# 64-expert layer: one stage with transposed hidden values, expert weights multiplied on GpSimd

## The edit

The three stages become one, `routed_ffn`, which goes through the tokens in 4 groups of 512. In it gate and up have 128 hidden values (two experts) on the partitions and 512 tokens along the free axis, so a chunk of hidden values is already the stationary operand of its four down matmuls, and there are no transposes of hidden values and no copies of them. There are 33 chunks in a group, 132 in all; down of a chunk comes 11 chunks after its gate and up. Now the expert weights run along the partitions: they are transposed, stored to DRAM, and read back by one DMA a chunk into 128x512 (256 KB), each of the two experts' rows repeated on 64 partitions, into a ring of 6 buffers. GpSimd, not VectorE, multiplies by them. The normalisation and the choice of experts of a group are spread over the chunks of the group before it, in nine pieces; those of the first group come ahead of its first chunk and beside its first nine. The program of the stage has no loop: all 132 chunks are written out.

```diff
--- before.py
+++ after.py
@@ -1492,84 +1492,287 @@
     return link
-def grouped_gate(nc, layer, aT, wT, gate_bias, lower, combine):
...
+def routed_ffn(nc, layer, x, zT, w, consts, scratch):
     E, GR = 64, 8
     EG = E // GR
+    GB = 4
+    GROUPS = NB // GB
+    CH = E // 2 + 1
+    N = GROUPS * CH
+    LAG = 11
+    RING, CRING, SRING = 13, 6, 3
+    WEIGH = LAG - 2
     with ExitStack() as ctx:
...
+        gate = m.sb("gate", [P, SRING, 512])
+        h = m.sb("h", [P, RING, 512])
+        share = m.sb("share", [P, CRING, 512])
+        Gp = [m.ps(f"gate_ps{i}") for i in range(2)]
+        Up = [m.ps(f"up_ps{i}") for i in range(2)]
+        Y = [m.ps(f"y{i}") for i in range(2)]
+        Z, L = m.ps("Z"), m.ps("L")
...
+        def at(n):
+
+            return divmod(n, CH)
+
+        def weighed(n):
+
+            g, c = at(n)
+            return g * (CH - 1) + min(c, CH - 1)
+
+        def part(i):
+            return slice(i * P, (i + 1) * P)
+
+        def group_at(n, c):
+
+            if n < 0:
+                return None
+            g, k = at(n)
+            return g + 1 if k == c and g + 1 < GROUPS else None
+
+        @block.gpsimd
+        def _(pool):
+            def root(g):
+                pool.wait_ge(spread_ready, g + 1)
+                nc.gpsimd.tensor_tensor(rstd[:, :], spread[:, :], consts["mhalf"][:, 0:GB],
+                                        ALU.pow).then_inc(rstd_ready, 1)
+
+            root(0)
+            for n in range(N + WEIGH):
+                if n >= WEIGH:
+                    i = n - WEIGH
+                    g, c = at(i)
+                    if c < CH - 1:
+                        slot = weighed(i)
+                        pool.wait_ge(landed[slot % CRING], 16 * (slot // CRING + 1))
+                        pool.wait_ge(product_ready, i + 1)
+                        nc.gpsimd.tensor_tensor(h[:, i % RING, :], h[:, i % RING, :], share[:, slot % CRING, :],
+                                                ALU.mult).then_inc(h_ready, 1)
+                if (g := group_at(n, 11)) is not None:
+                    root(g)
+
+        @block.sync
+        def _(sp):
+            for g in range(GROUPS):
+                sp.wait_ge(turnedw_ready, g + 1)
+                sp.dma_start(scratch[:, g * 512:(g + 1) * 512], turnedw[:, :]).then_inc(stored, 16)
+                sp.wait_ge(stored, 16 * (g + 1))
+                for c in range(CH - 1):
+                    i = g * (CH - 1) + c
+                    wait(sp, h_ready, i - CRING + 1)
+                    rows = bass.AP(tensor=scratch.tensor, offset=scratch.offset + 2 * c * NB * P + g * 512,
+                                   ap=[[NB * P, 2], [0, E], [1, 512]])
+                    sp.dma_start(share[:, i % CRING, :], rows).then_inc(landed[i % CRING], 16)
+
         @block.tensor
         def _(pe):
+            def turn_z(g):
+                pe.wait_ge(z_ready, GB * (g + 1))
+                for j in range(GB):
+                    last = nc.tensor.transpose(Z[:, part(j)], z[:, j, :], consts["ident"][:, :])
+                last.then_inc(zT_full, 1)
+
+            def logits(g):
+                pe.wait_ge(zT_ready, g + 1)
+                wait(pe, turnedw_ready, g)
+                for j in range(GB):
+                    last = nc.tensor.matmul(L[:, j * E:(j + 1) * E], zT[:, part(g * GB + j)], w["gw"],
+                                            start=True, stop=True)
+                last.then_inc(logit_full, 1)
+
+            def turn_weights(g):
+                pe.wait_ge(combine_ready, g + 1)
+                for j in range(GB):
+                    last = nc.tensor.transpose(L[0:E, part(j)], combine[:, j, :], consts["ident"][:, :])
+                last.then_inc(turnedw_full, 1)
+
+            turn_z(0)
+            logits(0)
+            for n in range(N + LAG):
+                if n < N:
+                    g, c = at(n)
+                    src, cols = zT[:, g * 512:(g + 1) * 512], part(c)
+                    if c == 0:
+                        pe.wait_ge(zT_ready, g + 1)
+                    wait(pe, gate_ready, n - 1)
+                    nc.tensor.matmul(Gp[n % 2][:, :], w["gate"][:, cols], src, start=True, stop=True).then_inc(gate_full, 1)
+                    wait(pe, product_ready, n - 1)
+                    nc.tensor.matmul(Up[n % 2][:, :], w["up"][:, cols], src, start=True, stop=True).then_inc(up_full, 1)
+                if n == LAG - 2:
+                    turn_weights(0)
+                if n >= LAG:
+                    g, c = at(n - LAG)
+                    if c == 0:
+                        wait(pe, out_ready, g - 1)
+                    if c < CH - 1:
+                        pe.wait_ge(h_ready, weighed(n - LAG) + 1)
+                    else:
+                        pe.wait_ge(product_ready, n - LAG + 1)
+                    for j in range(GB):
+                        last = nc.tensor.matmul(Y[g % 2][:, part(j)], h[:, (n - LAG) % RING, part(j)], w["down"][:, part(c)],
+                                                start=(c == 0 and j == 0), stop=(c == CH - 1 and j == GB - 1))
+                    last.then_inc(down_done, 1)
+                if (g := group_at(n, 14)) is not None:
+                    turn_z(g)
+                if (g := group_at(n, 16)) is not None:
+                    logits(g)
+                if (g := group_at(n, 31)) is not None:
+                    turn_weights(g)
 
         @block.scalar
         def _(act):
+            def take_z(g):
+                act.wait_ge(zT_full, g + 1)
+                nc.scalar.copy(zT[:, g * 512:(g + 1) * 512], Z[:, :]).then_inc(zT_ready, 1)
+
+            def score(g):
+                act.wait_ge(logit_full, g + 1)
+                wait(act, combine_ready, g)
+                nc.scalar.activation(scores[:, :, :], L[:, 0:GB * E].rearrange("p (b e) -> p b e", e=E),
+                                     ACT.Sigmoid).then_inc(scores_ready, 1)
+
+            def take_weights(g):
+                act.wait_ge(turnedw_full, g + 1)
+                wait(act, stored, 16 * g)
+                nc.scalar.copy(turnedw[:, :], L[0:E, :]).then_inc(turnedw_ready, 1)
+
+            take_z(0)
+            score(0)
+            for n in range(N):
+                act.wait_ge(gate_full, n + 1)
+                wait(act, product_ready, n - SRING + 1)
+                nc.scalar.activation(gate[:, n % SRING, :], Gp[n % 2][:, :], ACT.Silu).then_inc(gate_ready, 1)
+                if n == LAG - 2:
+                    take_weights(0)
+                if (g := group_at(n, 14)) is not None:
+                    take_z(g)
+                if (g := group_at(n, 16)) is not None:
+                    score(g)
+                if (g := group_at(n, 31)) is not None:
+                    take_weights(g)
 
         @block.vector
         def _(dve):
             v = nc.vector
+            link = chain(dve, own)
+
+            def statistics(g):
+                for j in range(GB):
+                    v.bn_stats(stats[:, j, :], x[:, g * GB + j, :]).then_inc(stats_ready, 1)
+                for j in range(GB):
+                    dve.wait_ge(stats_ready, g * GB + j + 1)
+                    v.bn_aggr(mv[:, j, :], stats[:, j, :]).then_inc(mv_ready, 1)
+                dve.wait_ge(mv_ready, GB * (g + 1))
+                wait(dve, rstd_ready, g)
+                v.tensor_scalar(spread[:, :], mv[:, :, 1], LN_EPS, None, ALU.add).then_inc(spread_ready, 1)
+
+            def scaled(g):
+                dve.wait_ge(rstd_ready, g + 1)
+                wait(dve, zT_full, g)
+                for j in range(GB):
+                    v.tensor_scalar(z[:, j, :], x[:, g * GB + j, :], mv[:, j, 0:1], rstd[:, j:j + 1],
+                                    ALU.subtract, ALU.mult).then_inc(z_ready, 1)
+
...
+            def choose(g, piece):
+
+                if piece == 0:
+                    dve.wait_ge(scores_ready, g + 1)
+                    link(v.tensor_tensor(biased[:, :, :], scores[:, :, :],
+                                         w["gb"].unsqueeze(1).to_broadcast([P, GB, E]), ALU.add))
+                    link(v.tensor_reduce(top[:, :], by_group[0], AX.X, ALU.max))
+                    link(v.tensor_tensor(by_group[1], by_group[0], spread_to[0], ALU.is_equal))
...
+                if piece == 8:
+                    link(v.tensor_scalar(total[:, :], total[:, :], 2.5, None, ALU.mult))
+                    wait(dve, turnedw_full, g)
+                    v.tensor_tensor(combine[:, :, :], a[:, :, :], total[:, :].unsqueeze(2).to_broadcast([P, GB, E]),
+                                    ALU.mult).then_inc(combine_ready, 1)
+
+            statistics(0)
+            scaled(0)
+            for n in range(N + LAG + 1):
+                if n < N:
+                    dve.wait_ge(gate_ready, n + 1)
+                    dve.wait_ge(up_full, n + 1)
+                    wait(dve, down_done, n - RING + 1)
```

(94 more changed lines are left out.)

## What the kernel has to compute

```python
x = x + _L1_ffn_ref(_layernorm(x, axis=-1), gate_w, gate_bias, We_gate, We_up, We_down, Ws_gate, Ws_up, Ws_down)

E, F, K, G, TG, SCALE = 64, 64, 8, 8, 4, 2.5
def _gate(x, gate_w, gate_bias):
    scores = jax.nn.sigmoid(x @ gate_w.T)
    sc = scores + gate_bias[None, :]
    group_scores = jax.lax.top_k(sc.reshape(T, G, E // G), 2)[0].sum(-1)
    _, gidx = jax.lax.top_k(group_scores, TG)
    ...
    masked = jnp.where(smask > 0, sc, -jnp.inf)
    _, tidx = jax.lax.top_k(masked, K)
    tw = jnp.take_along_axis(scores, tidx, axis=1)
    tw = tw / (tw.sum(-1, keepdims=True) + 1e-20)
    return (tidx, tw * SCALE)
...
def body(acc, ws):
    wg, wu, wdn, cw = ws
    hmid = jax.nn.silu(x @ wg) * (x @ wu)
    return (acc + cw[:, None] * (hmid @ wdn), None)
...
shared = jax.nn.silu(x @ Ws_gate) * (x @ Ws_up) @ Ws_down
return y + shared
```

## The kernel as it stood

| what | value |
|---|---|
| median of 3 runs | 3425.56 us (3424.86 to 3426.16) |
| profiled execution, its time and its span | 3429.53 us, 3427.7 us |
| busy share of the span | TensorE 87%, VectorE 63%, ScalarE 39%, GpSimd 24% |
| this layer, from the first statistic of its normalisation to its last addition to x | 1141.99 to 1598.2 us |
| its last normalisation and first logits | about 1150 us |
| its gate and up matmuls, 128x512 | 512 records, 0.60 us mean |
| its down matmuls, its transposes | 1056 and 528 records of 128x128 |
| VectorE gate times up, 128x512 | 0.688 us mean, 128 times |
| VectorE times expert weights, 128x512 | 0.692 us mean, 128 times |
| ScalarE Silu, 128x512 | 0.598 us mean |
| loads of weights, 704 KB and 2244.5 KB | 4.2 us and 8.9 us from issue to landing |

### Profiler output for the unedited kernel

The page is one execution under the profiler, slowest core; times in us unless marked ns, Lnnn a source line. Parts: engine busy times, 40 slices in busy tenths (PEclk is TensorE's granted clock), DMA queues, the critical chain, the costliest instruction groups (busy, mean ns, idle before and its releaser), DMA issues. The chain is left out here.

```text
span 3427.7 us, 67550 instructions
## 1 busy us (share of the span) xinstructions
PE 2989.1 (87%) x24092; PEld 2213.0 (65%) x24092; DVE 2145.8 (63%) x5295; ACT 1328.5 (39%) x2674; POOL 832.3 (24%) x1204
## 2 busy tenths in 40 slices
PE   7588597979989499999998599788999879699998
PEld 5366364648867367667887499534999457455555
DVE  3277464269976544445664677398854556488885
ACT  3133132425544133334554255301544124455554
POOL 1276552000014100000000200165200444243342
PEclk9899698989999699999999699899999569799999
DMA  1100000000010000000000100000000000000000
GB/s 44 49 2 2 27 2 1 0 5 1 0 77 3 26 1 0 0 0 23 1 0 30 43 6 4 9 0 0 0 1 4 0 35 3 1 1 1 1 1 13
DMA packets 8352, 35.90 MB, mean 10 GB/s; under 512 B 1216, under 2 KB 5840, under 8 KB 6608
## 3 DMA queue, kind: packets, MB, share of 16 engines
q1 hardware_dynamic: 8144, 33.09, 2.6%
HBM read 32.02 MB, written 1.06 MB: 10 GB/s over the span
## 5 line engine op out<-in xcount | busy, mean ns | idle before, releaser
L2378 POOL TENSOR_TENSOR L3f_spots<-L3f_spots,L3f_value 128x256 bf16<-128x256 bf16 x256 | 168.7, 695 | 262.6 <-DVE L3f_spots L2536 262.6
L2490 ACT ACTIVATE L3f_expd<-L3f_A,L3f_offset 128x512 f32<-128x512 f32 x256 | 162.2, 684 | 136.2 <-PE L3f_A L2398 136.2
L1952 DVE TENSOR_TENSOR L1f_h<-L1f_gate,L1f_up_ps 128x512 f32<-128x512 f32 x144 | 92.7, 644 | 181.9 <-ACT L1f_gate L1924 181.2
L2554 DVE SCALAR_TENSOR_TENSOR L3f_gated<-L3f_B,L3f_expd 128x1024 f32<-128x1024 f32 x128 | 156.6, 1224 | 67.2 <-ACT L3f_expd L2490 59.2
L1890 PEld LDWEIGHTS L1f_y<-weights,L1f_hT 128*128 128x128 f32 x1056 | 138.9, 192 | 59.3 <-issue 59.3
L1877 PE MATMUL L1f_gate_ps<-weights,L1f_src 128*128 128x512 f32 (+1 forms) x288 | 138.8, 564 | 31.2 <-POOL L1f_src L1863 31.2
L2398 PE MATMUL L3f_A<-weights,L3f_simsT 64*128 64x512 f32 x512 | 147.4, 651 | 6.2 <-ACT L3f_expd L2490 6.1
L2024 PE MATMUL L2f_values_up<-weights,L2f_values_src 128*128 128x512 f32 x256 | 128.3, 628 | 19.2 <-POOL L2f_values_src L1994 9.9
L2418 PE MATMUL L3f_W<-ident,L3f_gated 128*128 128x128 f32 x1024 | 141.2, 281 | 1.2 <-DVE L3f_gated L2554 1.2
L1890 PE MATMUL L1f_y<-weights,L1f_hT 128*128 128x128 f32 x1056 | 140.9, 275 | 0.0
L1924 ACT ACTIVATE L1f_gate<-L1f_gate_ps 128x512 f32<-128x512 f32 x144 | 81.0, 563 | 153.1 <-PE L1f_up_ps L1878 153.1
(11 more groups left out here) (678 smaller groups left out, 7817.8 us busy)
## 6 DMA issues: line engine op xcount, KB each, us to landing
weights<-in_w_L_ffn SPq DMA_DIRECT2D x1, 6432.0 KB, 17.9
weights<-in_w_L_ffn SPq DMA_DIRECT2D x1, 4644.0 KB, 13.7
weights<-in_w_L_ffn SPq DMA_DIRECT2D x1, 2837.0 KB, 9.7
weights<-in_w_L_attn SPq DMA_DIRECT2D x1, 2244.5 KB, 8.9
weights<-in_w_L_attn SPq DMA_DIRECT2D x1, 2112.0 KB, 7.9
weights<-in_w_L_ffn SPq DMA_DIRECT2D x1, 1996.0 KB, 8.4
weights<-in_w_L_xattn SPq DMA_DIRECT2D x1, 1890.0 KB, 7.0
x<-in_x SPq DMA_DIRECT2D x1, 1024.0 KB, 4.8
```

Source lines behind the costliest of these rows:

```text
L1952: nc.vector.tensor_tensor(h[:, r % ring, 0:n], gate[:, r % ring, 0:n], Up[r % 2][:, 0:n], ALU.mult).then_inc(gated_ready, 1)
L2378: nc.gpsimd.tensor_tensor(spots[:, g, :, :], spots[:, g, :, :], value[:, g, :].unsqueeze(1).to_broadcast([P, nk, K]), ALU.mult).then_inc(s ...
L2490: nc.scalar.activation(expd[:, p % 2, i, :], A[:, i, :], ACT.Exp, bias=offset[:, b % 2, h:h + 1]).then_inc(exp_ready, 1)
L2554: v.scalar_tensor_tensor(gated[:, p % 2, :, :], B[:, :, :], K + 0.5, expd[:, p % 2, :, :], ALU.is_gt, ALU.mult).then_inc(gated_ready, 1)
```

## On the chip

New time over old: 1.0748, so slower.

The kernel after took 3682.27 us (median; 3680.23 to 3685.76) against 3425.86 us before, a ratio of 1.0748 with a 95% interval of 1.0729 to 1.0766: 256 us slower. The prediction was 3340 us and faster.

A forecast was written before the change was run, and what follows sets the result against it. It took the layer's feed-forward part to be bound by TensorE. Its terms, 344 + 6 + 6 + 4 + 10 = 370 us against 456, made 86 us less: 3340 us, range 3320 to 3375.

The forecast's parts named there:

- TensorE costs 2.61 us a chunk: Feed-forward part: gate, up and down take 0.86 + 0.86 + 0.89 = 2.61 us a chunk, 344 us for 132 chunks.
- The transposes go (58 us): Feed-forward part: the change removes 528 transposes, some 58 us, all on the path.
- nearly all of the 55 us of normalisation and choice of experts is hidden: Ahead of the first matmul: normalisation and choice of experts, about 55 us before, are nearly all hidden.
- about 20 us are lost at the start: Layer start: about 6 us of exposed normalisation, about 4 of lower clock, 10 added for the first down's wait.
- 6 to small matmuls: TensorE in the layer: small transposes and logits add some 6 us.
- the 10 us for the late first down: Layer start: first down waits for choice, DRAM trip and GpSimd; eleven chunks, about 19 us, cover it, so 10 us added.
- GpSimd needs 1.27 us a multiplication: Steady part: a 128x512 GpSimd multiplication of two fp32 operands takes 1.27 us, against the limit of 2.61 us a chunk.
- The loads of expert weights, 256 KB each, have six buffers ahead: Steady part: the share loads, 256 KB each, have six buffers ahead; the sum gives them no time.
- The named way to the other side: GpSimd, slowed beside VectorE and fed through 256 KB repeated-row loads, takes 3.6 us a chunk: 3460 us; chance of slower 0.05.

## Review

### Why the prediction was wrong

The main cause: the 256 KB load of expert weights that each chunk needs had an outermost dimension of 2 (two experts, each row repeated on 64 partitions) and therefore ran at the pace of two of the sixteen DMA engines, 50 GB/s. A load took 5.27 us, GpSimd waited for it before each of its 128 multiplications (549 us in all), and TensorE, with 2.61 us of work a chunk, waited for GpSimd. The layer took 721.4 us where it had taken 456.2. With the load split in two, one for each expert, and nothing else changed, the kernel took 3331.47 us: 0.9719 of the time before (0.9703 to 0.9735). With one load and 128 different rows the kernel took 3686.2 us where the outermost dimension was 2, 3357.94 us where it was 4 and 3343.58 us where it was 128. The mean busy share of the 16 engines was 0.14 with 2 and 0.26 with 4, and two or three packets were under way at once with 2 (99% of the time), four or five with 4 (93%).

The Trainium skill states the rule: "DMA: Bandwidth & Descriptors", in "Why a DMA increments its semaphore by 16 and not by 1", says that a transfer is spread over the largest number of engines, at most 16, that divides the size of the slowest dimension (of those above 1) of both sides, and its "Rules for kernel authors" warn of a small outermost dimension. By that rule 2, 4 and 128 mean 2, 4 and 16 engines; these traces agree, with DMA shares of 0.14 and 0.26 where the loads set the pace, and up to sixteen packets or so at once with 128. Applied to the diff, it would have given 128 chunks at the pace of two engines before any run.

Point by point:

- TensorE costs 2.61 us a chunk, 344 us for 132 chunks: right. With the load split, gate, up and down follow each other at 2.61 us, and TensorE is 98.7% busy or more from 1200 to 1500 us.
- The transposes go (58 us), nearly all of the 55 us of normalisation and choice of experts is hidden, about 20 us are lost at the start and 6 to small matmuls, 370 us in all: right as a sum of what it named. With the load split the layer took 372.4 us. Of its parts, the 10 us for the late first down measured 8.6: a wait of 4.7 us before it, one of 1.2 before the transposes of the expert weights, and 2.7 lost to the lower clock behind it. That the kernel then took 3331.47 us and not 3340 comes from the rest of the program, 10.7 us shorter in the profiled execution than before the change; the forecast did not have that.
- GpSimd needs 1.27 us a multiplication: right, 1.270 us after the change and 1.281 with the load split. GpSimd was not the limit.
- The loads of expert weights, 256 KB each, have six buffers ahead, and the sum has no term for them: this is the step that failed. Buffers ahead hide the delay of a load; they didn't raise the rate at which loads complete, one in 5.27 us where a chunk needs one in 2.61. The loads of weights before the change (704 KB in 4.2 us, 2244.5 KB in 8.9 us: 1540 KB more in 4.7 us, some 330 GB/s) suggested that 256 KB would be no matter, but those have 128 rows outermost. A load with another nesting should have had a price of its own.
- The named way to the other side, GpSimd slowed by loads of repeated rows to 3.6 us a chunk and 3460 us, had the right place but too small a price (a chunk took 5.27 us) and the wrong reason: the multiplication was not slowed, and with no row repeated but the outermost dimension of 2 kept the loads came at the same 50 GB/s. It was given a chance of 0.05.

### What to carry to other kernels

When a change moves data from an engine's operand into a stream of DMA loads, write the stream as one more engine in the sum: bytes for each step over the rate that this shape of load gets, beside the other engines' time for the step. Look at the outermost dimension of each access pattern; a broadcast that puts a small count outermost (here two experts, each repeated 64 times) is better issued as one load for each, so that the 64 repeats come outermost (3682 us became 3331 with that alone). In a profile, a flat GB/s row with the DMA share near c/16 and a consumer that waits for a load before each step was here, for c of 2 and 4, the mark of a load confined to c engines. That more buffers would not mend it is argued and not tried: six were in flight, and the loads still came one in 5.27 us.

### What the runs showed that was not expected

The load split in two keeps the DMA engines busier than the bytes ask for. While the kernel ran with it at 2.61 us a chunk, its DMA share was 0.56 at 100 GB/s in the middle stretch; with 128 different rows in one load, 96 GB/s took a share of 0.34. A packet of 2 KB took 182 ns in the median in the first and 84 in the second. Repeated rows by themselves don't explain it: with an outermost dimension of 2 a packet took 84 ns with the rows repeated and without. The two kernels also differ in the number of loads and in the partitions that one load writes (64 and 128), so which of these costs the time, alone or together with the repeats, is open.

With the load split in two, GpSimd is busy nearly half the time, and VectorE's scaling of the tokens, a 128x128 operation from SBUF to SBUF, is slower: 936 ns on the mean over the 12 of later groups, against 343 ns in the kernel before (the kernel before, then the load split):

```profile
L157 DVE TENSOR_SCALAR L1f_norm_z<-x,L1f_norm_mv,L1f_norm_rstd 128x128 f32<-128x128 f32 x16 | 4.5, 343 | 1.3 <-POOL L1f_norm_rstd L201 1.3
L1696 DVE TENSOR_SCALAR L1f_z<-x,L1f_mv,L1f_rstd 128x128 f32<-128x128 f32 x12 | 10.5, 936 | 0.0
```

Two of its three later groups of four took 4.0 us instead of 1.1, and both lay within stretches in which GpSimd multiplied without a pause; with 128 different rows in one load nested as 4 by 32, where GpSimd paused between multiplications, each group took 1.1 us. That GpSimd's work is the reason is likely by this, but not shown. It cost a little: TensorE waited 1.3 us for the scaled tokens in each of the two cases, and these waits are what it lacks to 100% from 1200 to 1400 us.
